# An output bias moved from GpSimd onto TensorE, and one unit of matmuls issued earlier, in a two-layer graph attention kernel

## Chip, cores, metric

The kernel runs on one core of one Trainium2 chip. The metric is the device time in microseconds (us) of one launch; lower is better.

## What is computed

128 graphs of 128 nodes with 512 features go through two attention layers. The change concerns only the last step of the second layer, but the order of work around it involves all of them.

```python
# layer 0: h = relu(layernorm(x)); 8 heads, masked by adjacency and by a cosine gate
x = x + _L0_gnn_ref(h, adj, ...)
# layer 1: h = relu(layernorm(x)); 4 heads of 64
q, k, v = h @ Wq, h @ Wk, h @ Wv
sim = where(adj, q k^T * scale, -big)
out = softmax(sim) @ v
x = x + (out @ Wo + bo)          # x, bo: 512 wide; out: 256 wide
```

## The kernel before

**Number format.** Each fp32 operand of a matmul is split into an upper and a lower fp16 part, and each product is taken in three passes (upper x upper, upper x lower, lower x upper). The upper part is a ScalarE (ACT) copy, the lower part a subtraction on GpSimd (POOL) or VectorE (DVE). Activations are turned by transposing DMAs on SyncE's queue (SP).

**Slots.** The work is software-pipelined over slots; slot n does the scores of graph n, while other stages work on graphs up to 6 ahead and 5 behind. All loops are unrolled, and each engine runs its own hand-written list per slot, even slots and odd slots having different lists. A pair of slots (odd, even) handles two graphs of every stage; there are 64 pairs. An engine goes through its list in order, so what waits holds everything behind it.

**TensorE's lists.** Even slot: `scores`, `cosines`, `l1_scores` (units s1a, s1b), two halves of `m`, `weighted_sums`, `output` (unit wo), `v` (va), `l1_values` (lv), `v` (vb). Odd slot: `scores`, `cosines`, `q` (q01), `l1_sums` (o1e), `q` (q23), `weighted_sums`, `l1_sums` (o1o), `norms`, `k` (k01), `lq`, two transposes of inverse norms (bc0, bc1), `k` (k23), `lk`, `output` (wo). In the profile s_ps is `scores` and `weighted_sums`, c_ps is `cosines`, w_lk marks `lk`, w_o marks `output`.

**Units and banks.** A unit is one PSUM bank (128x512 fp32) of the tile `unit_ps`. Four banks go round in the order of the table `UNITS`; in each slot the table lists the units with the graph they work on relative to the slot. `start_unit` on TensorE waits until the previous user of the bank has been read out (`unit_out[bank]`), and `unit_full` counts the units that TensorE has finished. In the odd list before, lk follows lq in bank 2 and wo follows bc0 in bank 3.

**Layer 1's queries and keys.** `lq` and `lk` (24 matmuls of 128x256 each) cover both graphs of a pair. Their results are read twice: ACT's `lqk_upper` (line 822) writes the upper part, then DVE's `lqk_lower` (line 968) writes the lower part and releases the bank. `l1_scores`, third in the next even slot, waits for the release of lk's bank.

**The output.** `output(s)` multiplies the turned attention output `o_t` with `w_o`: 6 matmuls of 128x512 (2 chunks x 3 passes) for graph n-5. The bias is added on POOL: `result_bases` (line 559) in each even slot computes ybuf = x1 + bias_o for two graphs. DVE's `result` (line 1061) then computes ybuf = unit_ps * y_scale + ybuf, and SP's `store` sends ybuf out. On POOL `result_bases` stands between `keep_and_block` and `p1_lower(s, 4)`. `o_t` is turned by SP's `turn_o1` (line 424), which stands after `turn_x` and `load_x` in the odd list and first in the even list; ACT's next `o1_upper` (line 789) waits for that landing.

**Preparation.** Ahead of the slots the weights are scaled and split. A semaphore `scale_done` tells the engines that the scales are ready; `ones_in` counts small constants and must reach `ONES` before TensorE, ACT and DVE start their slots.

Of the kernel before, what the change touches and what calls it, by code (L numbers as in the profile page):

```python
# [30 lines left out]
BF16 = mybir.dt.bfloat16  # L31
F16 = mybir.dt.float16
U8 = mybir.dt.uint8
ALU = mybir.AluOpType
# [5 lines left out]
P = 128  # L40
# [21 lines left out]

UNITS = (
    (("s1a", -4), ("s1b", -4), ("m01", 2), ("m23", 2), ("wo", -5), ("va", 2), ("lv", -4), ("vb", 3)),
    (("q01", 1), ("o1e", -5), ("q23", 1), ("o1o", -4), ("norm", 1), ("k01", 1), ("lq", -3), ("bc0", 1), ("bc1", 1), ("k23", 1),
     ("lk", -3), ("wo", -5)),
)
BANKS = 4

# [51 lines left out]
def wait(engine, sem, count):  # L121

    if isinstance(count, int) and count <= 0:
        return
    engine.wait_ge(sem, count)
# [21 lines left out]
def build(nc, x, adj, map_w, map_b, q_w, q_b, k_w, k_b, gcn_map_w, gcn_map_b, gcn_W, Wq, Wk, Wv, Wo, bo, out):  # L147
    B, S, D = x.shape
# [12 lines left out]
    with ExitStack() as ctx:  # L161
        def sb(name, shape, dt=F32):
            return ctx.enter_context(nc.sbuf_tensor(name, shape, dt))

        def sem(name):
            return ctx.enter_context(nc.semaphore(name))
# [9 lines left out]
        w_o = [sb(f"w_o_{s}", [P, C1, D], F16) for s in ("hi", "lo")]  # L176

        ident = sb("ident", [P, P])
        head_sel = sb("head_sel", [P, C, H], BF16)
        minus_half = sb("minus_half", [P, 2 * H])  # L180
        largest = sb("largest", [P, NAMED])
# [5 lines left out]
        v_unscale = sb("v_unscale", [P, 2])  # L187
        v_unkept = sb("v_unkept", [P, 1])
        y_scale = sb("y_scale", [P, 1])
        col_map_b = sb("col_map_b", [P, C])  # L190
        col_qb = sb("col_qb", [P, C])
        col_kb = sb("col_kb", [P, C])
# [4 lines left out]
        bias_o = sb("bias_o", [P, D])  # L197
# [163 lines left out]
        p1_done = sem("p1_done")  # L361
        dir_hi = sem("dir_hi")
        dir_lo = sem("dir_lo")
        y_base = sem("y_base")
        settled_sp = sem("settled_sp")
        settled_pool = sem("settled_pool")
        settled_dve = sem("settled_dve")
# [18 lines left out]
                + [("gcn", None, 0)] + [("split", w_v, c) for c in range(C)] + [("bias_v", None, 0)]  # L386
                )
        SMALL_LOADS = 7
        ONES = 4
        L_AT = 2 * C  # L390
        TURNED_K = 3 * C + 1 + C
        BIAS_K = TURNED_K + C + 1
# [132 lines left out]
        def _(pool):  # L525
# [11 lines left out]


            pool.wait_ge(consts, 7)
            nc.gpsimd.memset(lv_sb[:, 0, :, :, DH:DH + 1], 1.0).then_inc(ones_in, 1)  # L540
            nc.gpsimd.memset(lv_sb[:, 1, :, :, DH:DH + 1], 0.0).then_inc(ones_in, 1)
            pool.wait_ge(largest_done, 1)
            nc.gpsimd.partition_all_reduce(top[:, 0:1], largest[:, 0:1], P, RED.absmax).then_inc(top_done, 1)
            pool.wait_ge(largest_done, NAMED)
# [3 lines left out]
            def h1_lower(s):  # L548
                if s.has(-2):
# [1 line left out]
                    a = s.n % 2  # L551
                    nc.gpsimd.tensor_tensor(h1_hl[:, a, 1, :], h1_sb[:, a, :], h1_hl[:, a, 0, :],  # L552
                                            ALU.subtract).then_inc(h1_lo, 1)

            def result_bases(s):
                for a in range(2):
                    if s.has(a - 5):
                        wait(pool, y_out, s.at(lambda t: 16 * (t + a - 6)))
                        nc.gpsimd.tensor_tensor(ybuf[:, (s.n + a) % 2, :], x1[:, (s.n + a - 5) % 8, :], bias_o[:, :],
                                                ALU.add).then_inc(y_base, 1)  # L560

            def o1_lower(s, behind):
                if s.has(-behind):
# [103 lines left out]
            def slot(s):  # L667
                if s.odd:
                    h1_lower(s)
                    squares_last(s)  # L670
                    keep_and_block(s)
                    x_lower(s)
                    o1_lower(s, 5)
                    q_lower(s, 0)
                    inverse_norms(s)
                    q_lower(s, 1)
                    e_lower(s)
                    directions_lower(s, 0)
                    directions_lower(s, 1)
                    norm_l1(s)  # L680
                    o1_lower(s, 4)
                else:
                    h1_lower(s)
                    v_lower(s)
                    keep_and_block(s)
                    result_bases(s)
                    p1_lower(s, 4)
                    e_lower(s)
                    p1_lower(s, 3)
                    norm_l1(s)  # L690
                    norm_l0(s)

            early_slots(B, slot)
            pool.wait_ge(scale_done, 2)
            pool.wait_ge(prep_copied, BIAS_K)
            nc.gpsimd.memset(v_sb[:, 0, :, :, DK:DK + 1], 1.0).then_inc(ones_in, 1)
            nc.gpsimd.memset(v_sb[:, 1, :, :, DK:DK + 1], 0.0).then_inc(ones_in, 1)
# [174 lines left out]
        def _(dve):  # L872
# [66 lines left out]
            def k_lower(s, half):  # L939
                if s.has(1):  # L940
                    dve.wait_ge(k_hi, s.at(lambda t: t + 1 + half + 1))
                    c = slice(2 * half, 2 * half + 2)
                    nc.vector.tensor_tensor(k_hl[:, 1, c, :], k_sb[:, c, :], k_hl[:, 0, c, :], ALU.subtract).then_inc(k_lo, 1)  # L943
# [112 lines left out]
            def result(s):  # L1056
                if s.has(-5):
                    u = s.unit("wo")
                    dve.wait_ge(unit_full, u.full)
                    dve.wait_ge(y_base, s.at(lambda t: t - 4))  # L1060
                    nc.vector.scalar_tensor_tensor(out=ybuf[:, s.n % 2, :], in0=unit_ps[:, u.bank, :], scalar=y_scale[:, 0:1],
                                                   in1=ybuf[:, s.n % 2, :], op0=ALU.mult,
                                                   op1=ALU.add).then_inc(unit_out[u.bank], 1)

            def slot(s):
                scores_mask(s)
                if s.odd:
                    q_features(s, 0)
                    o1_rows(s, 5)
                    q_features(s, 1)  # L1070
                    gate(s)
                    o1_rows(s, 4)
                    norm_sums(s)
                    attended(s)
                    k_features(s, 0)
                    x1_stats(s)
                    k_lower(s, 0)
                    lqk_lower(s, "lq", lq_hl, LQ, 0)
                    directions(s, 0)
                    directions(s, 1)  # L1080
                    k_features(s, 1)
                    k_lower(s, 1)
                    lqk_lower(s, "lk", lk_hl, LK, 1)
                    result(s)
                else:
                    l1_mask(s, 4)
                    l1_max(s, 4)
                    m_features(s, 0)
                    l1_mask(s, 3)
                    gate(s)  # L1090
                    l1_max(s, 3)
                    m_features(s, 1)
                    attended(s)
                    result(s)
                    x1_stats(s)
                    v_features(s, "va", 0)
                    x_stats(s)
                    lv_lower(s)
                    square_rest(s)
                    v_features(s, "vb", 1)  # L1100
# [28 lines left out]
            def other_scales():  # L1129
# [9 lines left out]
                for n, (src, _, _, _) in enumerate(st_l):  # L1139
# [25 lines left out]
                                        ALU.mult).then_inc(limit_step, 1)  # L1165
                dve.wait_ge(limit_step, 21)
                nc.vector.scalar_tensor_tensor(out=y_scale[:, :], in0=unscale[:, WO:WO + 1], scalar=H_SCALE,
                                               in1=v_unscale[:, 1:2], op0=ALU.mult, op1=ALU.mult).then_inc(scale_done, 1)

            splits = 0  # L1170
            for u, (kind, dst, part) in enumerate(PREP):
# [31 lines left out]
        def _(pe):  # L1203
# [62 lines left out]
                                               start=n == 0, stop=n == len(passes) - 1)  # L1266
                ins.then_inc(unit_full, 1)

            def rows(ps, w, h):

                passes = [(i, a, b) for i in range(w[0].shape[1]) for a, b in ((0, 0), (0, 1), (1, 0))]
                for n, (i, a, b) in enumerate(passes):
                    ins = nc.tensor.matmul(ps, h[:, a, i, :], w[b][:, i, :], start=n == 0,  # L1273
                                           stop=n == len(passes) - 1)
                return ins

# [84 lines left out]
            def output(s):  # L1361
                if s.has(-5):
                    pe.wait_ge(o1_in, s.at(lambda t: 16 * (t - 5 + 1)))
                    if not s.odd and s.has(-4):
                        u = s.unit("s1b")
                        pe.wait_ge(unit_out[u.bank], u.before + 1)
                    ps = start_unit(s, "wo")
                    rows(ps, w_o, o_t).then_inc(unit_full, 1)

            def m_part(s, half):  # L1370
                if s.has(2):
# [24 lines left out]
            def slot(s):  # L1396
                scores(s)
                cosines(s)
                if s.odd:
                    qk_part(s, "q", w_q, 0)  # L1400
                    l1_sums(s, 5)
                    qk_part(s, "q", w_q, 1)
                    weighted_sums(s)
                    l1_sums(s, 4)
                    norms(s)
                    qk_part(s, "k", w_k, 0)
                    lqk_part(s, "lq", w_lq)
                    spread_inv_norm(s, 0)
                    spread_inv_norm(s, 1)
                    qk_part(s, "k", w_k, 1)  # L1410
                    lqk_part(s, "lk", w_lk)
                    output(s)
                else:
                    l1_scores(s)
                    m_part(s, 0)
                    m_part(s, 1)
                    weighted_sums(s)
                    output(s)
                    v_part(s, "va", 0)
                    l1_values(s)  # L1420
                    v_part(s, "vb", 1)
# [22 lines left out]
```

## Time and profile before

| what | value |
|---|---|
| three runs | 2665.52, 2665.93, 2670.35 us; median 2665.93 |
| the profiled execution's own time | 2665.52 us |
| its span, first to last instruction | 2663.7 us |
| mean granted TensorE clock | 0.981 of 2.4 GHz |
| TensorE matmul busy | 2566.1 us (96%) |
| GpSimd busy | 2168.1 us (81%) |
| VectorE busy | 2060.3 us (77%) |
| ScalarE busy | 1710.0 us (64%) |

Busy time is the union of an engine's instructions. Each matmul's own duration overlaps the next one's, so what a matmul takes from the engine is the distance between starts and not its duration. 1.8 us of the execution's time lie outside the span.

### The profile page before, as it was taken

The page shows a single profiled execution, that of the slowest core. Times are in us where ns is not written, and L with a number is a line of the kernel's source. Part 1 is how long each engine was busy: PE and PEld are TensorE (multiplying, and loading weights), DVE is VectorE, ACT ScalarE, POOL GpSimd, SP SyncE. Part 2 cuts the span into 40 slices and gives each one's busy share as a digit, 9 for nine tenths or more (in the row PEclk, how much of TensorE's full clock was granted, in tenths as well). Part 3 has the DMA queues.
Part 4 walks back from the last instruction along what each step waited for, and adds up shares of the span by engine and source line. Part 5 has one row for each costly group of instructions (what it writes and reads, how often), then busy time and mean ns, then how long its engine had stood idle before and what let it go on. Part 6 is the DMA issues. An engine that isn't in the chain of part 4 may idle for free.

```text
span 2663.7 us, 78789 instructions
## 1 busy us (share of the span) xinstructions
PE 2566.1 (96%) x30681; PEld 2064.2 (77%) x30681; DVE 2060.3 (77%) x3456; ACT 1710.0 (64%) x4501; POOL 2168.1 (81%) x2449
## 2 busy tenths in 40 slices
PE   5789999999999999999999999999999999999995
PEld 3577888787788878878888887887888788788773
DVE  4267878878887888888788878888888878888873
ACT  1257667666766766766676676667667666766762
POOL 0368888888888888888888888888888888888873
PEclk7899999999999999999999999999999999999997
DMA  3145666556556656655665565566556556565643
GB/s 108 37 81 106 113 118 131 109 117 119 115 112 119 126 113 110 127 109 115 123 121 113 116 126 110 114 123 119 115 116 127 108 116 121 121 112 119 119 91 75
DMA packets 829123, 299.07 MB, mean 112 GB/s; under 512 B 772560, under 2 KB 778192, under 8 KB 828752
## 3 DMA queue, kind: packets, MB, share of 16 engines
q1 hardware_dynamic: 828752, 294.04, 56.4%
q8 instruction: 244, 4.00, 0.6%
q14 instruction: 127, 1.04, 0.1%
HBM read 75.80 MB, written 33.55 MB: 41 GB/s over the span
## 4 chain that ended last, share of the span: by engine, by line
PE 89%; POOL 3%; DVE 3%; ACT 2%; DMA 2%; issue 1%; SPq 1%; DVEq 0%; ACTq 0%; POOLq 0%
PE unit_ps L1265 47%; PE unit_ps L1273 24%; PE s_ps L1283 4%; PE s_ps L1323 3%; PE c_ps L1283 3%; PE unit_ps L1342 2%; PE unit_ps L1357 2%; PE unit_ps L1283 2%; PE unit_ps L1333 1%; POOL inv_norm L625 1%; DMA o_t<-o_hl 1%; ACT e_ec L708 1%; DVE qk_hl L943 1%; POOL inv_rows L631 1%; PE unit_ps L1234 1%
## 5 line engine op out<-in xcount | busy, mean ns | idle before, releaser
L708 ACT ACTIVATE e_ec<-e_ec,neg_mx 128x128 f32<-128x128 f32 x1024 | 397.9, 391 | 4.2
L1265 PE MATMUL unit_ps<-h_t,w_m_hi 128*128 128x256 f16 x2048 | 342.2, 274 | 9.5 <-DMA h_t<-h_hl 9.5
L1265 PE MATMUL unit_ps<-h_t,w_k_hi 128*128 128x256 f16 x2048 | 344.4, 273 | 0.0
L1265 PE MATMUL unit_ps<-h_t,w_q_hi 128*128 128x256 f16 x2048 | 342.8, 273 | 0.0
L1273 PE MATMUL unit_ps<-w_v_hi,h_t 128*128 128x512 f16 x1024 | 324.9, 379 | 0.0
L576 POOL TENSOR_TENSOR e_ec<-e_ec 128x1024 f16<-128x1024 f32 x128 | 287.6, 2247 | 15.7 <-ACT e_ec L735 15.7
L1265 PE MATMUL unit_ps<-h_t,w_m_lo 128*128 128x256 f16 x1024 | 280.4, 274 | 0.0
L1265 PE MATMUL unit_ps<-h_t,w_k_lo 128*128 128x256 f16 x1024 | 280.1, 274 | 0.0
L1265 PE MATMUL unit_ps<-h_t,w_q_lo 128*128 128x256 f16 x1024 | 279.1, 273 | 0.0
L943 DVE TENSOR_TENSOR qk_hl<-qk_sb,qk_hl 128x512 f16<-128x512 f32 x128 | 164.7, 1287 | 117.7 <-ACT qk_hl L797 117.6
L1265 PEld LDWEIGHTS unit_ps<-h_t,w_m_hi 128*128 128x128 f16 x2048 | 196.1, 98 | 39.0 <-issue 9.9
L920 DVE SCALAR_TENSOR_TENSOR qk_sb<-unit_ps,unscale,bias_q 128x512 f32<-128x512 f32 x128 | 96.1, 751 | 165.1 <-PE unit_ps L1265 163.8
L1265 PEld LDWEIGHTS unit_ps<-h_t,w_k_hi 128*128 128x128 f16 x2048 | 196.3, 98 | 21.8
L1265 PEld LDWEIGHTS unit_ps<-h_t,w_q_hi 128*128 128x128 f16 x2048 | 191.0, 98 | 27.2
L552 POOL TENSOR_TENSOR h_hl<-h_sb,h_hl 128x512 f16<-128x512 f32 x128 | 148.5, 1160 | 73.4 <-ACT h_hl L770 73.4
L625 POOL TENSOR_TENSOR inv_norm<-sq_sum,minus_half 128x16 f32<-128x16 f32 x64 | 186.5, 2914 | 26.4 <-DVE sq_sum L1002 26.4
L889 DVE SCALAR_TENSOR_TENSOR e_ec<-c_ps,e_ec 128x1024 f32<-128x1024 f32 x128 | 156.2, 1220 | 51.0 <-ACT e_ec L708 51.0
L708 ACT ACTIVATION_READ_ACCUMULATOR e_ec<-e_ec,neg_mx 128x1 f32 x1024 | 194.3, 190 | 0.0
L1273 PE MATMUL unit_ps<-w_v_lo,h_t 128*128 128x512 f16 x512 | 194.0, 379 | 0.0
L1273 PE MATMUL unit_ps<-w_o_hi,o_t 128*128 128x512 f16 x512 | 176.6, 386 | 14.5 <-DMA o_t<-o_hl 12.2
L1273 PEld LDWEIGHTS unit_ps<-w_v_hi,h_t 128*128 128x128 f16 x1024 | 100.2, 98 | 113.9
L797 ACT ACTIVATE qk_hl<-qk_sb 128x512 f16<-128x512 f32 x256 | 158.4, 625 | 46.4 <-DVE qk_sb L920 42.1
(175 smaller groups left out, 7722.7 us busy)
## 6 DMA issues: line engine op xcount, KB each, us to landing
xa<-in_x_dram SPq DMA_DIRECT2D x128, 256.0 KB, 3.4
xres<-in_x_dram SPq DMA_DIRECT2D x128, 256.0 KB, 2.8
out_dram<-ybuf SPq DMA_DIRECT2D x128, 256.0 KB, 2.5
h_t<-h_hl SPq DMA_TRANSPOSE x256, 3.2
ec_t<-e_ec SPq DMA_TRANSPOSE x256, 3.2
adj_in<-in_adj_dram SPq DMA_DIRECT2D x128, 16.0 KB, 2.0
p_t<-p_hl SPq DMA_TRANSPOSE x128, 3.3
o_t<-o_hl SPq DMA_TRANSPOSE x128, 3.8
```

Of the source, the lines that this page charges most:

```text
L552: nc.gpsimd.tensor_tensor(h1_hl[:, a, 1, :], h1_sb[:, a, :], h1_hl[:, a, 0, :], ALU.subtract).then_inc(h1_lo, 1)
L576: nc.gpsimd.tensor_tensor(e_hl[:, 1], e_sb[:, :, :], e_hl[:, 0], ALU.subtract).then_inc(e_lo, 1)
L625: nc.gpsimd.tensor_tensor(inv_norm[:, :], sq_sum[:, :], minus_half[:, :], ALU.pow).then_inc(inv_norm_done, 1)
L708: ins = nc.scalar.activation(e[:, h, :], e[:, h, :], ACT.Exp, bias=neg[:, h:h + 1], scale=SCALE, accum_out=sums[:, h:h + 1])
L797: nc.scalar.activation(dst[:, 0, c, :], src[:, c, :], ACT.Copy).then_inc(done, 1)
L889: nc.vector.scalar_tensor_tensor(out=e_sb[:, :, :], in0=c_ps[:, :, :].rearrange("p a (b n) -> p (a b) n", b=4), scalar=THRESHOLD * DIR_SCA ...
L920: nc.vector.scalar_tensor_tensor(out=dst[:, c0:c0 + 2, :], in0=unit_ps[:, u.bank, :].rearrange("p (c n) -> p c n", c=2), scalar=factor, in ...
L943: nc.vector.tensor_tensor(k_hl[:, 1, c, :], k_sb[:, c, :], k_hl[:, 0, c, :], ALU.subtract).then_inc(k_lo, 1)
L1265: ins = nc.tensor.matmul(out, w[a][:, i, c * P:(c + 1) * P], h[:, :, b, i, :], start=n == 0, stop=n == len(passes) - 1)
L1273: ins = nc.tensor.matmul(ps, h[:, a, i, :], w[b][:, i, :], start=n == 0, stop=n == len(passes) - 1)
L1283: ins = nc.tensor.matmul(outs[half][c], st[r, a, c, cols], mv[r, b, c, cols], start=n == 0, stop=n == 2)
L1323: ins = nc.tensor.matmul(av(p // 4)[:, p % 4, :], ec_t[:, a, p, :], v_sb[:, b, (s.n - 1) % 4, head_at(p), 0:DK + 1], start=n == 0, stop=n ...
```

## The change

It has four parts. (1) `result_bases` is removed from POOL; DVE's `result` adds x1 directly and waits for the store of two slots ago itself. (2) Each `output` gets one more matmul ahead of its six: the stationary operand `three_rows` (128x128 bf16, ones in rows 0, 32 and 64, zero elsewhere) times the moving operand `bias_y` (128x512 bf16), which holds the bias divided by y_scale, split into three bf16 parts in those rows. (3) `bias_y` is made on POOL during preparation by seven instructions, `three_rows` by four memsets; DVE makes one more reciprocal, `y_unscale`, ahead of `scale_done`. (4) In the odd slot wo is placed before lk instead of after it, in `UNITS`, on TensorE (`output(s)` before `lqk_part(s, "lk", w_lk)`) and on DVE (`result(s)` before `lqk_lower(s, "lk", ...)`). By the order of the table wo then follows lq in bank 2 and lk follows bc0 in bank 3. ACT's and SP's lists stay as they are.

```diff
-    (("q01", 1), ("o1e", -5), ... ("k23", 1),
-     ("lk", -3), ("wo", -5)),
+    (("q01", 1), ("o1e", -5), ... ("k23", 1), ("wo", -5),
+     ("lk", -3)),
...
-        ONES = 4
+        ONES = 9
...
+            nc.gpsimd.memset(three_rows[:, :], 0.0).then_inc(ones_in, 1)
...
+            for part in range(3):
+                nc.gpsimd.memset(three_rows[32 * part:32 * part + 1, :], 1.0).then_inc(ones_in, 1)
...
-            def result_bases(s):
-                for a in range(2):
-                    if s.has(a - 5):
-                        wait(pool, y_out, s.at(lambda t: 16 * (t + a - 6)))
-                        nc.gpsimd.tensor_tensor(ybuf[:, (s.n + a) % 2, :], x1[:, (s.n + a - 5) % 8, :], bias_o[:, :],
-                                                ALU.add).then_inc(y_base, 1)
...
-                    result_bases(s)
...
             pool.wait_ge(scale_done, 2)
+            nc.gpsimd.tensor_scalar(bias_o[:, :], bias_o[:, :], y_unscale[:, :], None, ALU.mult)
+            nc.gpsimd.tensor_copy(bias_y[:, :], bias_o[:, :])
+            nc.gpsimd.tensor_tensor(ybuf[:, 0, :], bias_o[:, :], bias_y[:, :], ALU.subtract)
+            nc.gpsimd.tensor_copy(bias_y[32:64, :], ybuf[32:64, 0, :])
+            nc.gpsimd.tensor_copy(bias_y[64:128, :], ybuf[64:128, 0, :])
+            nc.gpsimd.tensor_tensor(ybuf[64:128, 1, :], ybuf[64:128, 0, :], bias_y[64:128, :], ALU.subtract)
+            nc.gpsimd.tensor_copy(bias_y[64:128, :], ybuf[64:128, 1, :])
...
-                    dve.wait_ge(y_base, s.at(lambda t: t - 4))
+                    wait(dve, y_out, s.at(lambda t: 16 * (t - 6)))
-                                                   in1=ybuf[:, s.n % 2, :], op0=ALU.mult,
+                                                   in1=x1[:, (s.n - 5) % 8, :], op0=ALU.mult,
...
+                    result(s)
                     lqk_lower(s, "lk", lk_hl, LK, 1)
-                    result(s)
...
+                nc.vector.reciprocal(y_unscale[:, :], y_scale[:, :]).then_inc(scale_done, 1)
...
                     ps = start_unit(s, "wo")
-                    rows(ps, w_o, o_t).then_inc(unit_full, 1)
+                    nc.tensor.matmul(ps, three_rows[:, :], bias_y[:, :], start=True, stop=False)
+                    rows(ps, w_o, o_t, first=False).then_inc(unit_full, 1)
...
+                    output(s)
                     lqk_part(s, "lk", w_lk)
-                    output(s)
```

(The semaphore waits between the seven instructions are left out above.)

## Rows read from the trace of the kernel before

**Rows 1.** Page, part 1: busy us (share) xinstructions by engine

```profile
PE 2566.1 (96%) x30681; PEld 2064.2 (77%) x30681; DVE 2060.3 (77%) x3456; ACT 1710.0 (64%) x4501; POOL 2168.1 (81%) x2449
```

**Rows 2.** Stretches: us, busy by engine (PE, PEld, DVE, ACT, POOL), PEclk, DMA share, GB/s

```profile
300.00:1000.00 700.00, 697.83 (x8545) 565.77 (x8545) 569.16 (x954) 475.21 (x1259) 608.11 (x684) 1.00 0.62 118
...
2600.00:2664.00 64.00, 36.10 (x297) 22.77 (x294) 21.55 (x43) 17.43 (x40) 20.85 (x25) 0.77 0.31 70
```

**Rows 3.** Waits of PE, 200 to 2540 us: us in total, times, longest

```profile
PE unit_ps L1265 <- DVE lq_hl L968: 6.4, 6, 1.2
PE unit_ps L1342 <- POOL inv_rows L631: 0.4, 1, 0.4
```

**Rows 4.** Who waited for line 822, 300 to 2500 us: us in total, times

```profile
L822 ACT ACTIVATE lk_hl<-unit_ps,unscale x57: 687/688/689, 318.8 to 2498.7; 128x512 f16<-128x512 f32 x57
...
  DVE lk_hl L968: 22.4, 52
```

**Rows 5.** Chain that ended last, one pair: start us, us, what

```profile
1312.13 0.67 PE c_ps L1283 x24
...
1350.91 0.67 PE c_ps L1283 x24
```

**Rows 6.** Timeline of PE around the end of an odd slot

```profile
1328.78 0.38 PE L1265 MATMUL unit_ps<-h_t,w_lk_hi 128*128 128x256 f16 x2
...
1331.40 0.38 PE L1273 MATMUL unit_ps<-w_o_hi,o_t 128*128 128x512 f16 x1
...
1332.47 0.38 PE L1273 MATMUL unit_ps<-w_o_hi,o_t 128*128 128x512 f16 x1
1332.79 0.84 PE L1283 MATMUL s_ps<-qk_hl 64*128 64x128 f16 x24
...
1334.14 0.83 PE L1283 MATMUL unit_ps<-lk_hl,lq_hl 64*128 64x128 f16 x24
```

**Rows 7.** Timeline of ACT, same slot; in brackets the idle before and its releaser

```profile
1325.45 0.42 ACT L789 ACTIVATE o_hl<-o_sb 128x256 f16<-128x256 f32 x1 [3.86 <-DMA o_t<-o_hl]
...
1331.60 0.69 ACT L822 ACTIVATE lk_hl<-unit_ps,unscale 128x512 f16<-128x512 f32 x1 [1.20 <-PE unit_ps L1265]
```

**Rows 8.** Timeline of DVE, same slot

```profile
1327.04 0.74 DVE L968 SCALAR_TENSOR_TENSOR lq_hl<-unit_ps,unscale,lq_hl 128x512 f16<-128x512 f32 x1
...
1330.43 1.51 DVE L943 TENSOR_TENSOR qk_hl<-qk_sb,qk_hl 128x512 f16<-128x512 f32 x1 [0.70 <-ACT qk_hl L797]
1332.32 0.75 DVE L968 SCALAR_TENSOR_TENSOR lk_hl<-unit_ps,unscale,lk_hl 128x512 f16<-128x512 f32 x1 [0.38 <-ACT lk_hl L822]
1332.98 0.74 DVE L1061 SCALAR_TENSOR_TENSOR ybuf<-unit_ps,y_scale,ybuf 128x512 f32<-128x512 f32 x1
1333.74 1.22 DVE L878 SCALAR_TENSOR_TENSOR e_ec<-adj_in,s_ps 128x1024 f32<-128x1024 uint8 x1
```

**Rows 9.** Chain that ended last, near the end

```profile
2605.93 2.79 PE unit_ps L1265 x24
...
2609.47 0.76 DVE lk_hl L968
...
2610.28 0.86 PE unit_ps L1283 x24
...
2657.76 2.75 PE unit_ps L1273 x6
```

**Rows 10.** Timeline of POOL, even slot of the pair

```profile
1338.93 2.51 POOL L559 TENSOR_TENSOR ybuf<-x,bias_o 128x512 f32<-128x512 f32 x2
1341.90 1.16 POOL L571 TENSOR_TENSOR p_hl<-p_sb,p_hl 128x512 f16<-128x512 f32 x1 [0.46 <-ACT p_hl L729]
```

**Rows 11.** Timeline of POOL, end of preparation

```profile
80.93 0.20 POOL L665 TENSOR_TENSOR shift<-nm,rstd 128x2 f32<-128x2 f32 x1
84.40 0.24 POOL L696 MEMSET v_sb<- 128x32 f16 x1 [3.27 <-DVE bias_k L1192]
...
95.12 2.27 POOL L590 TENSOR_TENSOR h_hl<-xa,h_hl 128x512 f16<-128x512 f32 x2 [10.34 <-ACT h_hl L782]
```

More of the change, by code:

```diff
@@ L64 @@
     (("s1a", -4), ("s1b", -4), ("m01", 2), ("m23", 2), ("wo", -5), ("va", 2), ("lv", -4), ("vb", 3)),
-    (("q01", 1), ("o1e", -5), ("q23", 1), ("o1o", -4), ("norm", 1), ("k01", 1), ("lq", -3), ("bc0", 1), ("bc1", 1), ("k23", 1),
-     ("lk", -3), ("wo", -5)),
+    (("q01", 1), ("o1e", -5), ("q23", 1), ("o1o", -4), ("norm", 1), ("k01", 1), ("lq", -3), ("bc0", 1), ("bc1", 1), ("k23", 1), ("wo", -5),
+     ("lk", -3)),
 )
@@ L178, in build @@
         ident = sb("ident", [P, P])
+        three_rows = sb("three_rows", [P, P], BF16)
+        bias_y = sb("bias_y", [P, D], BF16)
         head_sel = sb("head_sel", [P, C, H], BF16)
@@ L189, in build @@
         y_scale = sb("y_scale", [P, 1])
+        y_unscale = sb("y_unscale", [P, 1])
         col_map_b = sb("col_map_b", [P, C])
@@ L363, in build @@
         dir_lo = sem("dir_lo")
-        y_base = sem("y_base")
+        bias_step = sem("bias_step")
         settled_sp = sem("settled_sp")
@@ L539, in _ @@
             pool.wait_ge(consts, 7)
+            nc.gpsimd.memset(three_rows[:, :], 0.0).then_inc(ones_in, 1)
             nc.gpsimd.memset(lv_sb[:, 0, :, :, DH:DH + 1], 1.0).then_inc(ones_in, 1)
             nc.gpsimd.memset(lv_sb[:, 1, :, :, DH:DH + 1], 0.0).then_inc(ones_in, 1)
+            pool.wait_ge(ones_in, 3)
+            for part in range(3):
+                nc.gpsimd.memset(three_rows[32 * part:32 * part + 1, :], 1.0).then_inc(ones_in, 1)
+            pool.wait_ge(ones_in, 6)
             pool.wait_ge(largest_done, 1)
@@ L694, in _ @@
             pool.wait_ge(scale_done, 2)
+            nc.gpsimd.tensor_scalar(bias_o[:, :], bias_o[:, :], y_unscale[:, :], None, ALU.mult).then_inc(bias_step, 1)
+            pool.wait_ge(bias_step, 1)
+            nc.gpsimd.tensor_copy(bias_y[:, :], bias_o[:, :]).then_inc(bias_step, 1)
+            pool.wait_ge(bias_step, 2)
+            nc.gpsimd.tensor_tensor(ybuf[:, 0, :], bias_o[:, :], bias_y[:, :], ALU.subtract).then_inc(bias_step, 1)
+            pool.wait_ge(bias_step, 3)
+            nc.gpsimd.tensor_copy(bias_y[32:64, :], ybuf[32:64, 0, :]).then_inc(bias_step, 1)
+            nc.gpsimd.tensor_copy(bias_y[64:128, :], ybuf[64:128, 0, :]).then_inc(bias_step, 1)
+            pool.wait_ge(bias_step, 5)
+            nc.gpsimd.tensor_tensor(ybuf[64:128, 1, :], ybuf[64:128, 0, :], bias_y[64:128, :], ALU.subtract).then_inc(bias_step, 1)
+            pool.wait_ge(bias_step, 6)
+            nc.gpsimd.tensor_copy(bias_y[64:128, :], ybuf[64:128, 1, :]).then_inc(ones_in, 1)
+            pool.wait_ge(ones_in, 7)
             pool.wait_ge(prep_copied, BIAS_K)
@@ L1167, in other_scales @@
                 nc.vector.scalar_tensor_tensor(out=y_scale[:, :], in0=unscale[:, WO:WO + 1], scalar=H_SCALE,
-                                               in1=v_unscale[:, 1:2], op0=ALU.mult, op1=ALU.mult).then_inc(scale_done, 1)
+                                               in1=v_unscale[:, 1:2], op0=ALU.mult, op1=ALU.mult).then_inc(limit_step, 1)
+                dve.wait_ge(limit_step, 22)
+                nc.vector.reciprocal(y_unscale[:, :], y_scale[:, :]).then_inc(scale_done, 1)
             splits = 0
@@ L1267, in features, with rows @@
                 ins.then_inc(unit_full, 1)
-            def rows(ps, w, h):
+            def rows(ps, w, h, first=True):
                 passes = [(i, a, b) for i in range(w[0].shape[1]) for a, b in ((0, 0), (0, 1), (1, 0))]
                 for n, (i, a, b) in enumerate(passes):
-                    ins = nc.tensor.matmul(ps, h[:, a, i, :], w[b][:, i, :], start=n == 0,
+                    ins = nc.tensor.matmul(ps, h[:, a, i, :], w[b][:, i, :], start=first and n == 0,
                                            stop=n == len(passes) - 1)
```

## The prediction

> **What bounds the kernel now.** First the page's busy shares [rows 1]: TensorE stands at 96%, the others at 64 to 81%. A share is a mean, so I next read the table of stretches [rows 2]: between 300 and 1000 us TensorE is busy 697.8 of 700 us at full clock, so its idle time lies in the preparation and in the last slots (36 of 64 us busy at a mean clock of 0.77). The waits of TensorE between 200 and 2540 us [rows 3] come to 6.8 us in seven waits, 0.11 us for each pair of slots. The chain of work that ended last [rows 5] is TensorE alone in that stretch; from one `cosines` to the same a pair later it takes 1350.91 - 1312.13 = 38.78 us. So in steady state anything added to TensorE's stream lengthens the run, and anything removed from another engine gives back at most those 0.11 us. What decides this change is then (a) what a matmul adds and (b) whether TensorE's new order makes it wait.
>
> **The bias matmul.** It has the shape of the six after it. First and last of the six start at 1331.40 and 1332.47 [rows 6]: five distances in 1.07 us, 0.214 us each (the 0.38 us of a row is its length in the pipe, which overlaps the next). That the operand is bf16 and only three rows hold ones should change nothing: all 128 rows and 512 columns are streamed. 128 outputs are issued; those of slots 5 to 125 (121) fall where TensorE is full: 121 x 0.214 = 25.9 us. From below the cost is bounded by nothing (if each hid in a wait; there are no such waits at `output` in rows 3), from above by the price at the lower clock, 2.75 / 6 = 0.46 us [rows 9]. I take 0.214, since the steady clock is 1.00 [rows 2].
>
> The Trainium skill ("TensorE: Matmul & The Clock Gate", section "Back-to-back issue gap") says that in a stream of weight load and matmul pairs the sustained spacing at 512 columns is about 131 ns, and about 216 ns only for the isolated gap. The rows show the second number inside such a stream. By the page's figure the term would be 15.9 us instead of 25.9 us; the measurement decides.
>
> **lk behind wo: a new wait.** In the next even slot `l1_scores` needs lk's lower part, which comes by ACT (upper), then DVE (lower). Before, wo (six matmuls, 1.28 us), `scores` and `cosines` lay between; now only the latter two. The chain, counted from the start of the first matmul behind lk (1331.40 [rows 6]): ACT starts at 1331.60 and takes 0.69 [rows 7]; DVE starts at 1332.32 and ends at 1333.07 [rows 8]; that is 1.67 us. How soon TensorE follows is shown near the end, where DVE ends at 2609.47 + 0.76 = 2610.23 and `l1_scores` starts at 2610.28 [rows 9]: 0.05 more, so 1.72 us. The cover that is left: `scores` starts 0.11 behind the last matmul before it (1332.79 - 1332.47 - 0.21) and `l1_scores` starts 1.35 after `scores` (1334.14) [rows 6]: 1.46 us. TensorE waits 1.72 - 1.46 = 0.26 us, call it 0.27 with rounding, where before it had 1.0 us to spare. Is the chain as tight in all pairs? In 52 of 57 steady pairs DVE waited for ACT's upper part of lk [rows 4], so it comes straight from TensorE's end. In the new order `result` (0.74) stands between `k_lower` and lk's lower part on DVE; `k_lower` ends at 1331.94 [rows 8], with `result` at 1332.7, while ACT ends 1.5 us (seven matmuls) later than before, at 1333.8. So `result` is hidden. The wait falls in the pairs whose lk is in slots 3 to 125: 62 x 0.27 = 16.7 us. Bounds: nothing, and 0.27 + 0.4 (the time by which DVE's `k_lower` would have to run over) = 0.67 us, 41.5 us in all. I take 0.27, since each link is read from a row.
>
> What is behind the wait: all of TensorE's even list (m, `weighted_sums`, wo, v). On DVE lk's lower part now stands right ahead of `scores_mask`, which moves from 1.05 us behind wo's end (1333.74 against 1332.69 [rows 6, 8]) to about 1.7 us: 0.65 us later. That delays the masks, the exponentials and POOL's `p1_lower`, but TensorE's own list is 0.27 + 0.21 us later by then, and every consumer of that chain is a slot away. I cost it at nothing; if it isn't covered, it is the third rival.
>
> **wo ahead of lk: can it start?** Bank: wo now takes bank 2 behind lq, the same release that lk waited for. lq's lower part ends at 1327.04 + 0.74 = 1327.78 [rows 8], lk started at 1328.78 [rows 6]: 1.0 us to spare, and the six waits of 6.4 us in rows 3 are this one in bad pairs; they stay, with wo as the waiter. Data: the odd slot's `o_t` landed when ACT's `o1_upper` could start, 1325.45 [rows 7], 3.3 us ahead of the place where wo goes. Hidden. lk's new bank, bc0's, is released by DVE's product ahead of `k_features`, and DVE had done both and waited 0.70 us for ACT before 1330.43 [rows 8]; lk's new place is 1328.78 + 7 x 0.214 = 1330.28. Hidden. On SP the odd slot's `store` is ready about 1 us earlier and nobody waits for it.
>
> **POOL's relief.** `result_bases` is 2.51 us per pair [rows 10]. But POOL's next instruction had waited 0.46 us for ACT [rows 10]; the freed time becomes a wait of 3 us in the same place, and all that follows keeps its time. Worth nothing, at most the 0.4 us that rows 3 put down to POOL. DVE's `result` reads x1 in place of ybuf: same shape, same time; its wait on a store of two slots ago is met.
>
> **Preparation.** POOL's seven instructions fall between 81.1 and the memset at 84.40, itself 10.3 us ahead of POOL's next work at 95.12 [rows 11]. None is in the trace as such; the nearest row, a 128x512 tensor_tensor, is half of 2.51, 1.26 us [rows 10]. Seven of these are 8.8 us and end at about 90, so they are hidden even at that bound; from below, 3 us. The DVE reciprocal and its wait sit on the chain to `scale_done`: small DVE instructions as in the tail of the page are near 0.2 us; I add 0.2 (bounds 0 and 0.5).
>
> **Last slots.** TensorE isn't full there and latencies count. The mask of slot 126 is 0.65 + 0.21 = 0.9 us later. In slots 127 and 129 lk starts behind seven matmuls (1.5 us); there `l1_scores` was released by lk directly [rows 9], so the first adds 1.5 and the second is mostly covered by the values unit. The last two outputs, in series, add 0.46 each [rows 9]. 0.9 + 1.5 + 0.9 = 3.3, less some cover: I take 3.0 us (bounds 1 and 5).
>
> **Sum.** 25.9 + 16.7 + 0.2 + 3.0 = 45.8 us on the profiled execution's own 2665.52 us (span 2663.7 and 1.8 around it): 2711.3 us, 1.7% slower. The execution is the lowest of three runs, 0.4 us under their median, so no correction. The three runs spread over 4.8 us; 0.2%, 5.3 us, is about what can be told from no change.
>
> **Rivals.**
> 1. No new wait: `l1_scores` is released in time, as lk's chain overlaps more than I count. Then 25.9 + 3.2 = 29.1: 2694.6 us. Against it: the 1.67 us are read from rows and the cover is shorter by 1.28.
> 2. The page's spacing of 131 ns is what an added matmul costs. 128 more weight loads would then hide: the term worked out from the page above is 10 us less, 2701 us. In rows alone: if half of the added matmul hid, 13 us less, 2698 us. Against: the five distances in rows 6.
> 3. The delayed DVE chain isn't absorbed: `k_lower` took 1.51 us in rows 8 and other pairs may be tighter, so masks and norms come late as well. Each 0.3 us per pair costs 62 x 0.3 = 18.6: 2730 us. Against: in rows 3 these chains made TensorE wait only 0.4 us in all.
> 4. Not slower: POOL's queue sets the pace, and TensorE's stream is only stretched to it (the page warns that a busy TensorE need not be at its peak). POOL is freed of 2.51 us a pair, TensorE gets 0.43 + 0.27 = 0.70, so it decides from 28% of the relief coming back; at half, 62 x (1.26 - 0.70) = 35 us less, 2631 us. Against: `p1_lower` waits for ACT right behind the removed work [rows 10], and the distances of 0.214 us are regular.
>
> **Chances.** My sum 0.70 (own range 2705 to 2718, from 0.2 to 0.35 us of wait and the bounds of the last slots); rival 1 0.11; rival 2 0.04; rival 3 0.13; rival 4 0.02, of which half within 0.2%. The range 2692 to 2722 takes in the sum and rivals 1 and 2 and leaves out 3 and 4, 0.15. Faster 0.01, same 0.01, slower 0.98.
>
> **What would show it.** Right: the period of a pair grows from 38.78 to about 39.5 us; wo has seven matmuls at 0.214 us; the waits of TensorE gain a row of `l1_scores` for DVE's lk of about 60 times 0.27 us; POOL's busy time falls by about 160 us and its wait ahead of `p1_lower` grows to 3 us. Wrong: that row is absent or near 0.6 us, waits for transposed data appear at wo, or waits for `inv_rows` or masks grow.

## The result: 1.8% slower, and the profile after

The changed kernel takes 2715.11 us (median of five runs, 2714.8 to 2716.24) against 2667.18 us before (2665.52 to 2670.35): a ratio of 1.0181, 95% interval 1.0171 to 1.0193, 47.9 us more. The prediction was 45.8 us more, 2711.3 us. The profiled execution took 2716.03 us with a span of 2714.2, 50.5 us more than the span before.

The page's busy times, and the stretches that answer to those before [rows 1, 2]:

```profile
PE 2603.4 (96%) x30809; PEld 2075.9 (76%) x30809; DVE 2066.0 (76%) x3457; ACT 1699.2 (63%) x4501; POOL 2013.7 (74%) x2332
```

```profile
300.00:1000.00 700.00, 693.63 (x8456) 558.86 (x8457) 559.58 (x931) 460.44 (x1225) 551.69 (x633) 1.00 0.60 115
2600.00:2715.00 115.00, 75.53 (x810) 53.62 (x808) 53.53 (x97) 44.26 (x122) 44.13 (x53) 0.83 0.37 77
```

GpSimd (POOL) lost 154 us of work, and nothing came of it. TensorE is busy 693.6 of 700 us where it had 697.8: it now waits somewhere. The chain that ended last, over a whole pair [rows 5] and then around the end of its odd slot (start, length, what):

```profile
1333.02 0.67 PE c_ps L1298 x24
...
1353.99 0.70 ACT lk_hl L835
...
1354.71 0.76 DVE lk_hl L981
...
1355.52 0.84 PE unit_ps L1298 x24
...
1372.52 0.67 PE c_ps L1298 x24
```

```profile
1351.33 2.63 PE unit_ps L1280 x24
```

From `cosines` to the same a pair later it is 1372.52 - 1333.02 = 39.50 us, where it was 38.78 and 39.5 were expected. The chain leaves TensorE once in a pair: from lk's matmuls to ACT (0.70), to DVE (0.76) and back to `l1_scores`. On TensorE and DVE the same place reads [rows 6, 8]:

```profile
1349.66 0.38 PE L1383 MATMUL unit_ps<-bias_y,three_rows 128*128 128x512 bf16 x1
1349.87 0.38 PE L1288 MATMUL unit_ps<-w_o_hi,o_t 128*128 128x512 f16 x1
...
1353.88 0.84 PE L1298 MATMUL s_ps<-qk_hl 64*128 64x128 f16 x24
1354.56 0.83 PE L1298 MATMUL c_ps<-dir_hl 64*128 64x128 f16 x24
1355.52 0.84 PE L1298 MATMUL unit_ps<-lk_hl,lq_hl 64*128 64x128 f16 x24
```

```profile
1351.30 1.44 DVE L956 TENSOR_TENSOR qk_hl<-qk_sb,qk_hl 128x512 f16<-128x512 f32 x1 [0.70 <-ACT qk_hl L810]
1352.66 0.74 DVE L1074 SCALAR_TENSOR_TENSOR ybuf<-unit_ps,y_scale,x 128x512 f32<-128x512 f32 x1
1354.71 0.75 DVE L981 SCALAR_TENSOR_TENSOR lk_hl<-unit_ps,unscale,lk_hl 128x512 f16<-128x512 f32 x1 [1.31 <-ACT lk_hl L835]
1355.38 1.21 DVE L891 SCALAR_TENSOR_TENSOR e_ec<-adj_in,s_ps 128x1024 f32<-128x1024 uint8 x1
```

The bias matmul starts 0.21 us ahead of the next, like the others. `result` (1352.66) ends well ahead of lk's lower part (1354.71), which had waited 1.31 us for ACT. `l1_scores` follows `cosines` by 0.96 us where `cosines` follows `scores` by 0.68: 0.28 us of waiting. The table of waits files it under the weight loads (PEld), which wait for the semaphore ahead of their matmuls, so TensorE's matmul rows alone would have missed it (waits, 200 to 2590 us: total, times, longest; [rows 3]):

```profile
PEld unit_ps L1298 <- DVE lk_hl L981: 17.5, 60, 0.3
```

```profile
PE unit_ps L1383 <- DVE lq_hl L981: 9.5, 9, 1.1
```

60 waits of 0.29 us for lk, as forecast; but also nine for lq where there were six, which was not. POOL's relief turned into a wait in the place expected [rows 10]:

```profile
1363.51 1.16 POOL L572 TENSOR_TENSOR p_hl<-p_sb,p_hl 128x512 f16<-128x512 f32 x1 [3.38 <-ACT p_hl L742]
```

And the seven instructions on `bias_y`, at the end of preparation [rows 11]:

```profile
81.59 1.58 POOL L695 TENSOR_SCALAR bias_o<-bias_o,y_unscale 128x512 f32<-128x512 f32 x1
...
87.71 0.61 POOL L706 CAST bias_y<-ybuf 64x512 bf16<-64x512 f32 x1
88.38 0.24 POOL L709 MEMSET v_sb<- 128x32 f16 x1
...
93.97 2.26 POOL L591 TENSOR_TENSOR h_hl<-xa,h_hl 128x512 f16<-128x512 f32 x2 [5.21 <-ACT h_hl L795]
```

They take 6.7 us (81.59 to 88.32) and POOL's next work still waits 5.2 us for ACT.

### The profile page after: what moved, and what is told of

It is laid out like the page before. It is cut to its first block, busy times and chain, and to the rows that moved or that the text cites. A ratio compares the mean times of both kernels' runs of the same rounds, so it can differ in the third digit from the quotient of the medians.

```text
span 2714.2 us, 78928 instructions
## 1 busy us (share of the span) xinstructions
PE 2603.4 (96%) x30809; PEld 2075.9 (76%) x30809; DVE 2066.0 (76%) x3457; ACT 1699.2 (63%) x4501; POOL 2013.7 (74%) x2332
## 4 chain that ended last, share of the span: by engine, by line
PE 82%; DVE 5%; ACT 3%; POOL 3%; DMA 3%; issue 2%; SPq 1%; ACTq 0%; DVEq 0%; POOLq 0%
PE unit_ps L1280 45%; PE unit_ps L1288 22%; PE s_ps L1338 3%; PE unit_ps L1298 2%; PE unit_ps L1357 2%; DVE lk_hl L981 2%; DMA o_t<-o_hl 2%; PE s_ps L1298 2%; ACT lk_hl L835 2%; PE unit_ps L1372 1%; PE c_ps L1298 1%; PE unit_ps L1348 1%; PE unit_ps L1383 1%; DVE qk_hl L956 1%; POOL h_hl L591 1%
## 5 line engine op out<-in xcount | busy, mean ns | idle before, releaser
L572 POOL TENSOR_TENSOR p_hl<-p_sb,p_hl 128x512 f16<-128x512 f32 x128 | 148.4, 1159 | 224.5 <-ACT p_hl L742 224.5
L956 DVE TENSOR_TENSOR qk_hl<-qk_sb,qk_hl 128x512 f16<-128x512 f32 x128 | 176.0, 1375 | 130.2 <-ACT qk_hl L810 130.2
L626 POOL TENSOR_TENSOR inv_norm<-sq_sum,minus_half 128x16 f32<-128x16 f32 x64 | 186.5, 2914 | 27.6 <-DVE sq_sum L1015 27.6
L802 ACT ACTIVATE o_hl<-o_sb 128x256 f16<-128x256 f32 x128 | 52.3, 409 | 212.0 <-DMA o_t<-o_hl 209.8
```

The lines of the kernel that those rows point to most:

```text
L572: nc.gpsimd.tensor_tensor(p1_hl[:, b, 1], p1_sb[:, b], p1_hl[:, b, 0], ALU.subtract).then_inc(p1_lo, 1)
L626: nc.gpsimd.tensor_tensor(inv_norm[:, :], sq_sum[:, :], minus_half[:, :], ALU.pow).then_inc(inv_norm_done, 1)
```

## The experiments

Every time is a median; the ratio is to the kernel before on the same chip, with its 95% interval.

**One part at a time.** First the matmul without the new order:

```diff
-                    output(s)
                     lqk_part(s, "lk", w_lk)
+                    output(s)
```

(and the same in `UNITS` and on DVE, against the changed kernel)

> The change with wo left behind lk, as before: bias matmul on TensorE, no bias work on GpSimd, old order. Theory (matmul and order are two separate costs that add up): the wait of TensorE for lk's lower part is gone, the period of a pair is 38.78 + 0.43 = 39.21 us, the time is that of before + 27 to 29 us, about 2694 to 2697. Rival (the matmul alone costs the whole 48 us): + 45 us or more. Rival (an added matmul costs 131 ns and not 214): + 17 us, period 39.04 us.

2697.48 us, ratio 1.0116 (1.0103 to 1.0130), 30.3 us more, at the upper end of what was expected. The period is 1350.69 - 1311.48 = 39.21 us, 0.43 more than before, so the two added matmuls of a pair cost 0.215 us each:

```profile
1311.48 0.67 PE c_ps L1298 x24
...
1350.69 0.67 PE c_ps L1298 x24
```

No wait for lk is left. The waits for lq are nine again (9.5 us), against six (6.4 us).

Then the new order alone, in the kernel before, with the bias on POOL:

> The kernel before with wo ahead of lk and nothing else: bias still added on GpSimd, six matmuls per output. Theory: TensorE waits 0.27 us for lk's lower part in some 60 pairs, period 39.05 us, + 17 us in the steady part and 2 to 4 us in the last slots, about 2686 to 2689. Rival (lk's chain is only exposed together with the added matmul): no difference. Rival (later masks and norms cost as well): + 25 us or more.

2688.52 us, ratio 1.0084 (1.0070 to 1.0097), 21.3 us more. Period 39.08 us, and the wait is there without any bias matmul:

```profile
1319.81 0.67 PE c_ps L1283 x24
...
1358.89 0.67 PE c_ps L1283 x24
```

```profile
PEld unit_ps L1283 <- DVE lk_hl L968: 17.1, 60, 0.3
```

The two parts add up within the noise: 1.16% + 0.84% = 2.00%, with 1.81% measured for both, each to about 0.13%. The steady part of the traces, from `l1_scores` of slot 4 to that of slot 126, tells it more closely: 27.6 us more with the matmul alone, 18.5 with the order alone, 46.0 together, and 45.2 in the changed kernel.

Last, POOL's relief alone (this kernel leaves the bias out):

```diff
-                    result_bases(s)
...
-                    dve.wait_ge(y_base, s.at(lambda t: t - 4))
+                    wait(dve, y_out, s.at(lambda t: 16 * (t - 6)))
...
-                                                   in1=ybuf[:, s.n % 2, :], op0=ALU.mult,
+                                                   in1=x1[:, (s.n - 5) % 8, :], op0=ALU.mult,
```

> The kernel before with the bias work taken off GpSimd, VectorE adding x1 itself, and the bias left out of the result: no added matmul, old order. Theory: GpSimd's time was off the path, within 0.1% of before (2 us either way), period 38.78 us; its wait ahead of p1_lower grows by 2.5 us a pair. Rival (GpSimd's queue sets the pace): up to 35 us faster or more.

2665.9 us, ratio 0.9999 (0.9990 to 1.0008). 160 us of GpSimd work were worth nothing, and rival 4 is out.

**The price of one matmul, doubled.** The bias matmul twice in the changed kernel:

```diff
                     nc.tensor.matmul(ps, three_rows[:, :], bias_y[:, :], start=True, stop=False)
+                    nc.tensor.matmul(ps, three_rows[:, :], bias_y[:, :], start=False, stop=False)
```

> The changed kernel with the bias matmul issued twice, so that the bias is added twice. Theory: each such matmul takes 0.214 to 0.216 us from TensorE whatever is in its rows, + 26 to 28 us over the changed kernel, about 2742. Rival (a repeated load of the same stationary operand hides, 0.13 us each): + 16 us.

2744.28 us, ratio 1.0294 (1.0279 to 1.0309), 29.2 us above the changed kernel. The period is 39.94 us, again 0.43 to 0.44 more. The 131 ns of the Trainium skill ("TensorE: Matmul & The Clock Gate", section "Back-to-back issue gap") are not seen here, even when the same stationary operand is loaded twice in a row.

**Cover for lk, first try.** In the changed kernel, m's first half goes between `cosines` and `l1_scores` (on DVE its readout likewise goes ahead of `l1_mask`, and va waits for one bank more):

```diff
-    (("s1a", -4), ("s1b", -4), ("m01", 2), ("m23", 2), ...
+    (("m01", 2), ("s1a", -4), ("s1b", -4), ("m23", 2), ...
...
-                    l1_scores(s)
                     m_part(s, 0)
+                    l1_scores(s)
```

> The changed kernel with l1_scores moved behind the first half of m in the even slot (on TensorE, in the table of units and on VectorE). Theory: 2.6 us more lie between lk and l1_scores, so the wait of 0.27 us goes and the steady part gives back 16 to 17 us: about 2698 to 2701 against 2715 of the changed kernel. Rival (the time was not in that wait but in VectorE's later masks): these come no earlier, so 2715 stays or grows.

2710.76 us, ratio 1.0167 (1.0153 to 1.0180): 4.3 us back where 16 were expected. The wait for lk is gone from the table, yet the period is 1355.09 - 1315.66 = 39.43 us. The chain shows where it went:

```profile
1315.66 0.67 PE c_ps L1298 x24
1316.33 2.73 PE unit_ps L1280 x24
1319.06 0.78 PE unit_ps L1298 x24
1319.84 2.73 PE unit_ps L1280 x24
...
1351.69 2.62 PE unit_ps L1280 x24
1354.31 0.78 PE s_ps L1298 x24
1355.09 0.67 PE c_ps L1298 x24
```

24 matmuls of 128x256 take 2.62 us when the ones before them have 128-row operands too (1351.69) and 2.73 when they come right behind ones with 64-row operands (1316.33 and 1319.84); `cosines`, behind `scores`, takes 0.67 us for its 24 matmuls; `l1_scores`, as many of the same shape but behind m, takes 0.78, and so does `scores` behind lk (1354.31). So each change between 128-row and 64-row operands costs 0.11 us. Before, `l1_scores` stood behind `cosines` and shared their changes; here it brings two of its own, 0.22 us, and these eat most of the 0.28 us. The Trainium skill ("TensorEngine Tiling (Array Packing)", section "Key Properties") says that changing the tiling mode drains TensorE; the trace agrees in that every change costs time, 0.11 us in this kernel, and shows the price, not the draining.

**Cover for lk, second try.** m's first half goes ahead of all three, so that they stay together (on DVE too its readout now stands ahead of `scores_mask`):

> The changed kernel with the first half of m ahead of scores, cosines and l1_scores in the even slot, on TensorE and VectorE: the three with 64-row operands stay together, and 2.6 us more lie between lk and l1_scores. Theory (in the previous try, m between cosines and l1_scores, two more changes between 128-row and 64-row matmuls cost 0.11 us each and ate the wait's 0.27): now the full 16 to 17 us come back, about 2698 to 2700. Rival (these changes are not the cause): again about 2711. Rival (masks that come 2 us later make TensorE wait at wo or the sums): above 2711.

2795.81 us, ratio 1.0495 (1.0479 to 1.0511), far above everything. The wait for lk is gone, but two others have taken its place (200 to 2570 us):

```profile
PE unit_ps L1289 <- DVE lq_hl L981: 46.3, 32, 1.5
PE unit_ps L1358 <- POOL inv_rows L632: 41.5, 57, 1.9
```

Whether the changes of kind were the cause in the first try can't be read from this time, since the masks came some 2 us later and that cost far more. The last rival of its expectation came true, though not where it was put: the late chain ends at lq and at the inverse norms, one slot on.

**How much lateness the masks bear.** The changed kernel, with DVE's `result` back behind lk's lower part:

```diff
-                    result(s)
                     lqk_lower(s, "lk", lk_hl, LK, 1)
+                    result(s)
```

> The changed kernel with VectorE's result put back behind lk's lower part; TensorE keeps wo ahead of lk. Theory (the wait is lk's own way over ScalarE and VectorE, and result is hidden in either place): TensorE waits the same 0.27 us, the time stays within 0.2% of 2715. VectorE's masks come another 0.7 us later. Rival (later masks cost time): + 10 us or more. Rival (result ahead of lk's lower part is what made it late): 10 to 17 us less.

2739.97 us, ratio 1.0281 (1.0266 to 1.0296): 24.9 us above the changed kernel. The theory fell in its last part, and the time is that of the first rival. The wait for lk stays (59 times, 17.2 us), so `result` was indeed hidden; but `scores_mask` and all of VectorE's work behind it is another 0.7 us late, and the waits for lq rise from nine to 24 (30.7 us). One of them, followed back (chain that ended last):

```profile
1308.33 1.28 SPq L489
...
1309.65 0.58 SPq L498
...
1310.82 5.30 DMA o_t<-o_hl
...
1316.53 0.62 ACT qk_hl L810
...
1317.18 1.74 DVE qk_hl L956
1318.92 0.67 DVE lq_hl L981
```

SP turns the layer-0 input late (1308.33), then issues two loads (line 498), and only then `turn_o1`, whose landing takes 5.30 us here. ACT's `o1_upper` waits for it and holds up k's upper part behind it, DVE's `k_lower` follows, and lq's lower part last. In the median pair between 300 and 2560 us SP issues this `turn_o1` 1.4 us ahead of lq's first matmul, where it does so 2.4 us ahead in the changed kernel. Landings of `o_t` are spread from 2.4 to 6.3 us in this run (2.4 to 5.7 before, 2.4 to 6.7 in the changed kernel), so a small delay of all of them makes a wait in more pairs. `result` comes later here too, and with it SP's `store`, which holds up the even slot's `turn_o1` behind it; these runs don't tell the late masks from the late store.

A late landing alone doesn't make a wait of 1.1 us; a second step does. Here is one of the nine waits of the changed kernel, on GpSimd and then on VectorE:

```profile
1505.43 2.12 POOL L577 TENSOR_TENSOR e_ec<-e_ec 128x1024 f16<-128x1024 f32 x1
```

```profile
1505.44 2.66 DVE L956 TENSOR_TENSOR qk_hl<-qk_sb,qk_hl 128x512 f16<-128x512 f32 x1 [2.03 <-ACT qk_hl L810]
1508.02 0.74 DVE L981 SCALAR_TENSOR_TENSOR lq_hl<-unit_ps,unscale,lq_hl 128x512 f16<-128x512 f32 x1
```

The late landing makes `k_lower` start beside one of GpSimd's long subtractions. It ends 0.55 us behind it (1508.10 against 1507.55) and takes 2.66 us, where it takes 0.69 at its shortest; lq's lower part stands right behind it. In the five pairs with such a wait between 300 and 2560 us of the kernel before, `k_lower` took 2.19 to 2.51 us. So a pair has either no such wait or one of about 1 us.

**Taking the waits for lq away.** First in the kernel before, by ACT's order alone:

```diff
-                    o1_upper(s, 4)
                     qk_upper(s, "k", k_sb, k_hl, 0, k_hi)
                     lqk_upper(s, "lq", lq_hl, LQ)
+                    o1_upper(s, 4)
```

> The kernel before with one line moved in ScalarE's odd list: o1_upper(s, 4), which waits for the landing of o_t, behind the upper parts of k (first half) and lq. Theory: the six or so waits of 1.06 us for lq's lower part come from pairs in which that landing is late, and holds up lq's upper part; they vanish, 6 to 7 us less, about 2660 to 2661 (ratio 0.997 to 0.998). Rival (the late part is VectorE's, not the landing): no difference and the same waits.

2674.32 us, ratio 1.0032 (1.0020 to 1.0043), slower. The waits for lq are gone, as the theory has it, but a new one came (weight loads, 200 to 2570 us):

```profile
PEld unit_ps L1342 <- POOL inv_rows L631: 18.5, 60, 0.6
```

`k_lower` now starts earlier and runs beside POOL's copies of `inv_rows`:

```profile
1327.92 1.00 DVE L943 TENSOR_TENSOR qk_hl<-qk_sb,qk_hl 128x512 f16<-128x512 f32 x1
```

```profile
1327.78 1.63 POOL L631 COPY inv_rows<-inv_norm 128x512 f32<-128x512 f32 x2
```

The two copies take 1.63 us together. Over this run their median is 0.61 us and the longest took 1.07, with a mean of 0.84 where it was 0.63 before: about one of each two is lengthened. The Trainium skill ("SBUF — State Buffer", section "Who interferes with whom") says that a VectorE tensor_tensor with both inputs in SBUF contends with GpSimd's reads, that the shared ports are an exclusive lock, and that the order of issue decides who blocks. The trace agrees: what starts second is lengthened, `k_lower` to 1.00 us (0.69 at its shortest before) behind the first copy, and a copy to 1.07 behind `k_lower`.

Then with DVE's list changed too, so that `k_lower` comes later than the copies:

```diff
-                    o1_upper(s, 4)
-                    qk_upper(s, "k", k_sb, k_hl, 0, k_hi)
                     lqk_upper(s, "lq", lq_hl, LQ)
+                    o1_upper(s, 4)
+                    qk_upper(s, "k", k_sb, k_hl, 0, k_hi)
...
-                    k_lower(s, 0)
                     lqk_lower(s, "lq", lq_hl, LQ, 0)
                     directions(s, 0)
                     directions(s, 1)
+                    k_lower(s, 0)
```

> The kernel before with lq's parts taken out from behind the landing of o_t: ScalarE does lq's upper part, then o1_upper, then k's first upper part; VectorE does lq's lower part and the two direction products ahead of k's first lower part. Theory (the six waits of 1.06 us come from late landings; in the try before, k's lower part ran beside GpSimd's copies of inv_rows, which grew from 0.63 to 0.84 us; here it runs later than that): the waits for lq vanish and inv_rows causes none, 6 us less, about 2660, ratio 0.9975. Rival: k's second half on VectorE comes late and scores wait for it, 10 us or more slower.

2655.79 us, ratio 0.9949 (0.9934 to 0.9965). This beats both kernels. TensorE is busy 2299.5 of 2300 us in the steady part:

```profile
200.00:2500.00 2300.00, 2299.47 (x28243) 1868.55 (x28242) 1860.50 (x3138) 1560.92 (x4155) 2008.75 (x2255) 1.00 0.62 117
```

The span is 7.7 us shorter than before, near the 6 expected; the medians differ by 12.8 us. The rest is the choice of executions: the profiled one is the longest of the six, 2.0 us above their median, and the profiled one of the kernel before lies 3.0 us below that kernel's median on this chip. The last order, with `k_lower` between lq and the products:

> As the one before, but VectorE does k's first lower part ahead of the two direction products. Theory: lq's waits vanish as well; in pairs with a late landing k's lower part holds up the products and all behind them, so scores wait in those few pairs: 3 to 6 us less than before, ratio 0.998 to 0.999. Rival: as above.

2696.51 us, ratio 1.0102 (1.0086 to 1.0118): the rival held, and in every pair, not in a few. `k_lower` runs beside POOL's subtraction of 2.12 us (its row is like the one above) and takes 1.89 us in the mean (1.32 before), the products and k's second half slide behind it on DVE, and `scores` waits for k's second lower part 60 times (33.4 us). The order on one in-order engine is worth 41 us with the same instructions.

**The change again, without the waits for lq.** The same reordering in the changed kernel, and in the one with the matmul alone:

> The changed kernel with the same reordering of lq's parts as in the faster version of the kernel before. Theory (the change's price is the matmul, the wait for lk and some more waits for lq: nine against six): all waits for lq vanish, about 10 us less than the changed kernel, 2704 to 2706, period 39.48 us, and the wait for lk's lower part stays at 17 us.

2706.81 us, ratio 1.0152 (1.0136 to 1.0168). No wait for lq is left; that for lk is (59 times, 17.2 us), period 39.50 us. The reordering takes 8.3 us from the changed kernel, and in spans the change's price stays what it was: 2705.9 - 2656.0 = 49.9 us with it, 50.5 without (by medians 51.0, from two chips, and 47.9). In the steady part it is 43.7 us with it and 45.2 without, so the waits for lq are at most some 1.5 us of that price.

> The kernel with the bias matmul in the old order (wo behind lk) and the same reordering of lq's parts. Theory: no wait of TensorE is left in the steady part, so the distance to the version without the matmul is the matmul alone, 26 us in the steady part and 1 to 2 at its end: 27 to 28 us above 2656, about 2683.

2685.32 us, ratio 1.0073 (1.0058 to 1.0087), 29.5 us over the faster version by medians. In spans the matmul costs 2683.0 - 2656.0 = 27.0 us, as expected (the 2656.0 us are those of the long execution above). In the steady part, where no other wait disturbs, it is 25.7 us. The new order costs 2705.9 - 2683.0 = 22.9 us on top: 18.0 in the steady part, 17.2 of them the wait for lk, and 4.9 in the last slots.

## Why the prediction was right, and where it was not

**What bounds the kernel.** Right, and it decided the sign: TensorE was full, so GpSimd's relief counted nothing (ratio 0.9999 alone) and each added matmul its full distance.

**The bias matmul.** Predicted 0.214 us each, measured 0.215 by the period; the term for the steady part was 25.9 us, measured 25.7 between the two kernels without waits for lq. Rival 2 (131 ns) is out.

**The wait for lk.** Predicted 0.27 us in 62 pairs, 16.7 us; measured 60 waits and 17.5 us, and present with the order alone. The cover and the chain came out as read from the rows.

**The later masks.** Right in size in the steady part, and not for the reason given. I costed 0.65 us of lateness at nothing because each consumer is a slot away. The waits for lq, said to stay six, are nine; but the matmul alone, with the masks in their old place, has nine too, and the order alone seven (7.4 us), so the three more (3.1 us) can't be laid on the masks by these runs. But the reason was not enough: with VectorE another 0.7 us late, and `result` and `store` with it, the run was 24.9 us longer, at a place that the prediction had looked at and called unchanged. It came through because its lateness stopped short of that edge, and it did not know how near it was; that was luck.

**Preparation.** Seven instructions took 6.7 us, between the bounds of 3 and 8.8, and were hidden. `l1_scores` of slot 4 starts at 203.98 us against 204.65: 0.7 us less where 0.2 more was put. In the other runs it starts between 203.8 and 209.0 us, so a term of 0.2 can't be told.

**The last slots.** Mis-sized: 3.0 us, measured 6.0, from `l1_scores` of slot 126 to the end (2714.2 - 2623.95 = 90.25 against 2663.7 - 2579.45 = 84.25). With the matmul alone they grow by 3.5 us (87.8), with the order alone by 3.8 (88.1). I had priced the added matmul by itself in only two of the seven outputs that fall there, at 0.9 us. And I took the second wait of `l1_scores` for lk as mostly covered, but both grow by 1.3 us; in the changed kernel and in the kernel before:

```profile
2657.22 0.84 PE L1298 MATMUL unit_ps<-lk_hl,lq_hl 64*128 64x128 f16 x24 [1.57 <-DVE lk_hl L981]
2684.48 0.84 PE L1298 MATMUL unit_ps<-lk_hl,lq_hl 64*128 64x128 f16 x24 [1.57 <-DVE lk_hl L981]
```

```profile
2610.28 0.84 PE L1283 MATMUL unit_ps<-lk_hl,lq_hl 64*128 64x128 f16 x24 [0.27 <-DVE lk_hl L968]
2635.82 0.84 PE L1283 MATMUL unit_ps<-lk_hl,lq_hl 64*128 64x128 f16 x24 [0.27 <-DVE lk_hl L968]
```

The mask of slot 126, put at 0.9 us, is the smaller part: `weighted_sums` waits 0.37 us for it. The 2.24 us for which wo then waits for the second layer's mask stand in the kernel before as well (the last row here):

```profile
2625.17 0.88 PE L1338 MATMUL s_ps<-v_sb,ec_t 128*128 128x65 f16 x24 [0.37 <-DVE e_ec L891]
2628.29 0.59 PE L1383 MATMUL unit_ps<-bias_y,three_rows 128*128 128x512 bf16 x1 [2.24 <-DVE p_sb L915]
```

```profile
2583.55 0.38 PE L1273 MATMUL unit_ps<-w_o_hi,o_t 128*128 128x512 f16 x1 [2.24 <-DVE p_sb L902]
```

Behind this wait the granted clock falls to 0.50 in both kernels, and wo's matmuls start 0.43 us apart: from its second matmul on in the changed kernel, from its fourth on before.

**The sum.** In spans: steady part (from `l1_scores` of slot 4 to that of slot 126) 45.2 us, last slots 6.0, start -0.7, 50.5 in all. The steady part is 26 for matmuls, 17.5 for lk, 3 for lq, and some 1.5 less of small waits, for `inv_rows` and k's lower part among others, presumably since TensorE arrives later. Against the forecast of 45.8 that is two misses of about 3 us on the same side, and 0.9 us back at the start.

**Left open.** Why the matmul alone raises the waits for lq from six to nine, when the kernel with two bias matmuls has seven; landings of `o_t` vary from pair to pair and run to run, and each count is of one execution. Which of the masks and the store made the 24.9 us. Whether the second try's gain (no changes of kind) would show if the masks were not late.

## What to carry to other kernels

When one engine is full, work moved off another is worth nothing and what lands on the full one costs its whole distance between starts; price it by that distance, not by the duration. Before moving a unit up in an in-order list, read what stood as cover behind the unit it passes, and compare it with the chain over the other engines to its next reader. Work of another kind used as cover has a price of its own, and a helper engine that runs 0.65 us late for nothing can cost 25 us when it runs 0.7 us later still: look for rows with a few waits in them, they mark the edge.

## What the hardware showed that I had not expected

A change between matmuls with 128-row and with 64-row operands costs 0.11 us each way here. When an instruction of VectorE with two SBUF inputs and one of GpSimd overlap, the one that starts second is lengthened: a copy from 0.61 to 1.07 us, `k_lower` from 0.69 to 2.66 us beside a subtraction of 2.12. Its mean is 1.08 or 1.89 us by what it runs beside, and where it stands in DVE's list decided 41 us.
